# Own head's last rows, norms ahead of the K split, and the value sums copied by ScalarE

**Profile.** One profiled execution on the slowest core, in us unless ns is written; L12 is line 12 of the kernel. 1 busy time (PEld: TensorE's weight loads), 2 busy tenths in 40 slices (PEclk: granted clock), 3 DMA queues, 4 the chain that ended last, 5 costly groups with the idle time before them and its releaser, 6 DMA issues. The chain is left out here.

```text
span 820.2 us, 15693 instructions; the slowest of 8 cores (813.6 to 820.2 us)
## 1 busy us (share of the span) xinstructions
PE 739.7 (90%) x5635; PEld 697.7 (85%) x5635; DVE 566.3 (69%) x1045; ACT 469.5 (57%) x1008; POOL 448.2 (55%) x642
## 2 busy tenths in 40 slices
PE   3989999999999999999999999977678989999876
PEld 2889899899999999998999999975667878988865
DVE  2666676777677776767676766635466999889773
ACT  3666667676677667676686776422233445647330
POOL 4684675674674755865757748222114547676330
PEclk9899999999999999999999999999797999999999
DMA  5342231232342233323242422100325315332000
GB/s 148 83 106 51 71 91 53 70 89 53 73 94 73 71 67 55 64 53 70 44 71 46 64 46 39 19 5 1 71 90 159 96 50 181 100 132 78 1 1 13
DMA packets 43944, 56.22 MB, mean 69 GB/s; under 512 B 17430, under 2 KB 29402, under 8 KB 43868
## 3 DMA queue, kind: packets, MB, share of 16 engines
q1 hardware_dynamic: 43868, 55.22, 27.5%
HBM read 52.63 MB, written 0.33 MB: 65 GB/s over the span
## 5 line engine op out<-in xcount | busy, mean ns | idle before, releaser
L648 DVE SCALAR_TENSOR_TENSOR xa_kT<-xa_kbank,xa_bk,xa_kT 64x258 fp32r<-64x258 f32 x256 | 124.5, 486 | 71.2 <-ACT xa_kT L511 67.3
L903 PE MATMUL xa_vbank<-xa_v,xa_probsT 128*128 128x68 f32 x1024 | 125.7, 277 | 7.7 <-DVE xa_probsT L658 6.3
L903 PEld LDWEIGHTS xa_vbank<-xa_v,xa_probsT 128*128 128x128 f32 x1024 | 121.1, 194 | 13.4 <-issue 13.0
L511 ACT ACTIVATE xa_kT<-xa_kbank,xa_bk 128x516 fp32r<-128x516 f32 x128 | 88.3, 692 | 57.2 <-PE xa_kbank L858 55.2
L366 POOL TENSOR_TENSOR xa_ctx_lo<-xa_ctx_ring,xa_ctx_hi 128x516 fp32r<-128x516 f32 x64 | 84.4, 1319 | 55.5 <-ACT xa_ctx_hi L495 55.4
L524 ACT ACTIVATE xa_probs<-xa_score,xa_neg_max 128x257 f32<-128x257 f32 x256 | 100.5, 484 | 9.7 <-DVE xa_neg_max L654 9.6
L376 POOL TENSOR_TENSOR xa_q_heads_twice<-xa_wk,xa_head_masks 128x512 fp32r<-128x512 f32 x64 | 68.7, 1093 | 51.1 <-ACT xa_q_hi L506 51.1
L654 DVE TENSOR_REDUCE xa_neg_max<-xa_score 128x2 f32<-128x514 f32 x128 | 82.4, 683 | 2.7 <-PE xa_score L885 2.7
L858 PE MATMUL xa_kbank<-xa_ctx_hi,xa_wk_hi 128*128 128x258 f32 x256 | 80.4, 314 | 4.0 <-DVE xa_kT L648 3.3
L394 POOL TENSOR_TENSOR xa_last_part<-xa_v_last_rows,xa_probs 128x272 f32<-128x272 f32 x64 | 42.1, 658 | 70.8 <-issue 52.6
L871 PE MATMUL xa_vbank<-xa_wv_hi,xa_ctx_hi 128*128 128x256 f32 x256 | 77.9, 304 | 0.1
(11 more groups left out here) (308 smaller groups left out, 2028.3 us busy)
## 6 DMA issues: line engine op xcount, KB each, us to landing
xa_ctx_ring<-in_ctxT SPq DMA_DIRECT2D x64, 258.0 KB, 3.1
xa_v_last_rows<-v_last_dram SPq DMA_DIRECT2D x64, 136.0 KB, 4.2
mo_wv_raw<-in_mo_wv SPq DMA_DIRECT2D x16, 512.0 KB, 4.1
mo_wo_raw<-in_mo_wo SPq DMA_DIRECT2D x16, 512.0 KB, 4.6
xa_o_raw<-xa_o_sum SPq DMA_DIRECT2D x256, 8.5 KB, 1.8
mo_wqk_raw<-in_mo_wqk SPq DMA_DIRECT2D x4, 512.0 KB, 3.9
mo_wv_raw<-in_ff_w SPq DMA_DIRECT2D x4, 512.0 KB, 3.8
x<-in_x SPq DMA_DIRECT2D x14, 128.0 KB, 2.9
```

The lines of the kernel that those rows point to most:

```text
L511: nc.scalar.activation(kT[:, n % 2, c], kbank[c][:, 0:KEY_COLS].unsqueeze(1).to_broadcast([P, 2, KEY_COLS]), ACT.Identity, bias=bk[:, c:c ...
L648: ins = nc.vector.scalar_tensor_tensor(kT[group_rows[1 - half], n % 2, c, half], kbank[c][rows, 0:KEY_COLS], bk[rows, c:c + 1], kT[rows, n ...
L903: ins = nc.tensor.matmul(heads_out[:, gr].rearrange("p j d -> p (j d)"), probsT[:, gr // 2, 2 * kc + gr % 2], v[:, n % 2, kc, heads].rearr ...
```

**Timings so far.**

- time, median of 3: 829.11 us (829.11 to 831.47)
- the profiled execution: time, span: 822.03 us, 820.2 us (slowest core; cores 813.6 to 820.2)
- busy share of the span, TensorE matmul: 90%
- VectorE, ScalarE, GpSimd: 69%, 57%, 55%
- mean granted clock of that core: 0.962
- value sums plus last part, VectorE: 64 of 441 ns, 28.2 us
- last key's part, GpSimd: 64 of 658 ns, 42.1 us
- last value row loads: 64 of 136.0 KB, landing in 4.2 us
- gathers: 256 of 8.5 KB, landing in 1.8 us; a step's four issued in 2.41 us
- TensorE waiting for GpSimd's query heads, 40 to 500 us: 4.9 us

**Reference program.**

```python
x = x + xattn(layernorm(x), ctx, ctx)        # x 64 x 32 x 256, ctx 64 x 257 x 256, 16 heads of 16
x = x + linear_attn(layernorm(x))            # its key maximum runs over all batches
x = x + moe_attn_and_ffn(layernorm(x))
# xattn:
q = proj(query, Wq, bq) / sqrt(16); k = proj(key, Wk, bk); v = proj(value, Wv, bv)
attn = softmax(einsum('bhqd,bhkd->bhqk', q, k))
out = einsum('bhqk,bhkd->bhqd', attn, v) @ Wo.T + bo
```

**Patch.** The last key's value row is laid out by head position and loaded so that each partition holds only its own head's values of the 4 groups (68 columns for 272); GpSimd multiplies it into an extra slot of `o_sum`. ScalarE copies the value sums from their bank into the other slots, in place of VectorE's add. The gathers bring both parts, and VectorE adds them once a tile ahead of the reciprocal. The norms of a tile's fourth step stand ahead of the K split instead of behind it; the division stands behind the K split as before.

```diff
--- before.py
+++ after.py
@@ -120,12 +120,12 @@
         CTX_PARTS = 3
         ctx_hi, ctx_lo = (sb("xa_ctx_" + n, [P, CTX_PARTS, CH, KEY_COLS], F32R) for n in ("hi", "lo"))
         ctx_last = sb("xa_ctx_last", [P, CH, BATCH])
-        v_last = sb("xa_v_last", [BATCH, HEADS, VALUE_COLS])
-        v_last_rows = sb("xa_v_last_rows", [P, BPT, HEADS, VALUE_COLS])
-        last_part = sb("xa_last_part", [P, 2, GROUPS, GROUP_HEADS, VALUE_COLS])
-
-        o_sum = sb("xa_o_sum", [P, SUM_SLOTS, GROUP_HEADS, GROUPS, VALUE_COLS])
-        o_raw = sb("xa_o_raw", [P, 2, GROUP_HEADS, GROUPS, VALUE_COLS])
+        v_last = sb("xa_v_last", [BATCH, GROUP_HEADS, GROUPS, VALUE_COLS])
+        v_last_rows = sb("xa_v_last_rows", [P, BPT, GROUPS, VALUE_COLS])
+
+        LAST_PART = GROUP_HEADS
+        o_sum = sb("xa_o_sum", [P, SUM_SLOTS, GROUP_HEADS + 1, GROUPS, VALUE_COLS])
+        o_raw = sb("xa_o_raw", [P, 2, 2, GROUP_HEADS, GROUPS, VALUE_COLS])
         inv_sum = sb("xa_inv_sum", [P, GROUP_HEADS, GROUPS])
         stats = sb("xa_stats", [P, NORM_SLOTS, 2, 6])
         var_eps, half_var, guess, product = (sb("xa_" + n, [P, NORM_SLOTS, 2]) for n in ("var_eps", "half_var", "guess", "product"))
@@ -192,6 +192,7 @@
         pT_copied = [sem(f"xa_pT_copied{c}") for c in range(2)]
         last_weighed, o_summed, inv_ready, o_ready, o_divided, values_set = (
             sem("xa_" + n) for n in ("last_weighed", "o_summed", "inv_ready", "o_ready", "o_divided", "values_set"))
+        parts_added = sem("xa_parts_added")
         o_gathered = [sem(f"xa_o_gathered{b}") for b in range(BPT)]
         o_turned, oT_copied, x_biased, out_ready, x_updated = (sem("xa_" + n) for n in ("o_turned", "oT_copied", "x_biased", "out_ready", "x_updated"))
         yn_ready, yn_turned, ynT_copied = sem("xa_yn_ready"), sem("xa_yn_turned"), sem("xa_ynT_copied")
@@ -253,6 +254,11 @@
         def weight_head(n):
             return n // BPT - FIRST_WEIGHT_TILE
 
+        def wait_gathered(engine, n):
+
+            if n >= SUM_SLOTS:
+                engine.wait_ge(o_gathered[(n - SUM_SLOTS) % BPT], 16 * GROUP_HEADS * ((n - SUM_SLOTS) // BPT + 1))
+
         block = ctx.enter_context(nc.Block())
 
         @block.sync
@@ -270,7 +276,8 @@
             def load_row(n):
                 if n >= BPT:
                     sp.wait_ge(last_weighed, n - BPT + 1)
-                sp.dma_start(v_last_rows[:, n % BPT].rearrange("p h d -> p (h d)"), g.v_last_dram[n:n + 1, :].partition_broadcast(P)).then_inc(row_loaded[n % BPT], 16)
+                sp.dma_start(v_last_rows[:, n % BPT].rearrange("p g d -> p (g d)"),
+                             g.v_last_dram[n].unsqueeze(1).to_broadcast([GROUP_HEADS, SEQ, GROUPS * VALUE_COLS])).then_inc(row_loaded[n % BPT], 16)
 
             def gather_heads(n):
 
@@ -278,8 +285,10 @@
                 if b == 0 and t >= 2:
                     sp.wait_ge(o_divided, t - 1)
                 sp.wait_ge(o_summed, n + 1)
+                sp.wait_ge(last_weighed, n + 1)
                 for j in range(GROUP_HEADS):
-                    sp.dma_start(o_raw[SEQ * b:SEQ * (b + 1), t % 2, j], o_sum[SEQ * j:SEQ * (j + 1), n % SUM_SLOTS, j]).then_inc(o_gathered[b], 16)
+                    both = slice(j, LAST_PART + 1, LAST_PART - j)
+                    sp.dma_start(o_raw[SEQ * b:SEQ * (b + 1), t % 2, :, j], o_sum[SEQ * j:SEQ * (j + 1), n % SUM_SLOTS, both]).then_inc(o_gathered[b], 16)
 
             def load_x(t):
                 if t >= X_SLOTS:
@@ -301,7 +310,7 @@
             sp.dma_start(bv[:, :], io["xa_bv"]).then_inc(late_loaded, 16)
             load_batch(BPT)
             sp.wait_ge(last_copied, 1)
-            sp.dma_start(g.v_last_dram, v_last[:, :, :].rearrange("p h d -> p (h d)")).then_inc(last_stored, 16)
+            sp.dma_start(g.v_last_dram, v_last[:, :, :, :].rearrange("p j g d -> p j (g d)")).then_inc(last_stored, 16)
             load_batch(BPT + 1)
             sp.wait_ge(last_stored, 16)
             for n in range(BPT):
@@ -388,11 +397,9 @@
             def weigh_last(n):
                 pool.wait_ge(row_loaded[n % BPT], 16 * (n // BPT + 1))
                 pool.wait_ge(probs_ready, GROUPS * (n + 1))
-                if n >= 2:
-                    pool.wait_ge(o_summed, n - 1)
-                wide = [P, GROUPS, GROUP_HEADS * VALUE_COLS]
-                nc.gpsimd.tensor_tensor(last_part[:, n % 2].rearrange("p g j d -> p g (j d)"), v_last_rows[:, n % BPT].rearrange("p (g j) d -> p g (j d)", g=GROUPS),
-                                        probs[:, n % 2, :, KEYS - 1:KEYS].to_broadcast(wide), ALU.mult).then_inc(last_weighed, 1)
+                wait_gathered(pool, n)
+                nc.gpsimd.tensor_tensor(o_sum[:, n % SUM_SLOTS, LAST_PART], v_last_rows[:, n % BPT],
+                                        probs[:, n % 2, :, KEYS - 1:KEYS].to_broadcast([P, GROUPS, VALUE_COLS]), ALU.mult).then_inc(last_weighed, 1)
 
             def split_own(own, i):
 
@@ -409,7 +416,7 @@
             for n in range(2):
                 ins = nc.gpsimd.memset(v[:, n], 1.0)
             ins.then_inc(values_set, 1)
-            nc.gpsimd.memset(v_last[:, :, :], 1.0).then_inc(values_set, 1)
+            nc.gpsimd.memset(v_last[:, :, :, :], 1.0).then_inc(values_set, 1)
             refine_rstd(0, slice(0, EARLY), slice(0, 1))
             split_ctx(0)
             split_ctx(1)
@@ -516,6 +523,11 @@
                     act.wait_ge(values_set, 2)
                 nc.scalar.activation(v[:, n % 2, :, :, 0:HEAD_DIM], vbank[:, :].rearrange("p (c h d) -> p c h d", c=CH, h=HEADS), ACT.Copy).then_inc(v_copied, 1)
 
+            def copy_heads(n):
+                act.wait_ge(o_ready, n + 1)
+                wait_gathered(act, n)
+                nc.scalar.activation(o_sum[:, n % SUM_SLOTS, 0:LAST_PART].rearrange("p j g d -> p g j d"), heads_out, ACT.Copy).then_inc(o_summed, 1)
+
             def exps(n, c):
                 act.wait_ge(max_ready, 2 * n + c + 1)
                 if c == 0 and n >= 2:
@@ -575,6 +587,8 @@
                 if real:
                     exps(n, 0)
                     exps(n, 1)
+                if 0 < n <= BATCHES:
+                    copy_heads(n - 1)
                 if n + 2 < BATCHES:
                     round_k(n + 2, 0)
                     round_k(n + 2, 1)
@@ -657,21 +671,17 @@
                 dve.wait_ge(pT_ready, 2 * n + 2)
                 nc.vector.tensor_copy(probsT[:, 1], ptrans[:, :]).then_inc(pT_copied[1], 1)
 
-            def sum_heads(n):
-                dve.wait_ge(o_ready, n + 1)
-                dve.wait_ge(last_weighed, n + 1)
-                if n >= SUM_SLOTS:
-                    dve.wait_ge(o_gathered[(n - SUM_SLOTS) % BPT], 16 * GROUP_HEADS * ((n - SUM_SLOTS) // BPT + 1))
-                nc.vector.tensor_tensor(o_sum[:, n % SUM_SLOTS].rearrange("p j g d -> p g j d"), heads_out, last_part[:, n % 2], ALU.add).then_inc(o_summed, 1)
-
             def divide(t):
                 for b in range(BPT):
                     dve.wait_ge(o_gathered[b], 16 * GROUP_HEADS * (t + 1))
                 if t > 0:
                     dve.wait_ge(o_turned, t)
-                nc.vector.reciprocal(inv_sum[:, :, :], o_raw[:, t % 2, :, :, HEAD_DIM]).then_inc(inv_ready, 1)
+                both = o_raw[:, t % 2].rearrange("p a j g d -> p a (j g d)")
+                nc.vector.tensor_tensor(both[:, 0], both[:, 0], both[:, 1], ALU.add).then_inc(parts_added, 1)
+                dve.wait_ge(parts_added, t + 1)
+                nc.vector.reciprocal(inv_sum[:, :, :], o_raw[:, t % 2, 0, :, :, HEAD_DIM]).then_inc(inv_ready, 1)
                 dve.wait_ge(inv_ready, t + 1)
-                nc.vector.tensor_tensor(o_rows[:, :].rearrange("p (g j d) -> p j g d", g=GROUPS, j=GROUP_HEADS), o_raw[:, t % 2, :, :, 0:HEAD_DIM],
+                nc.vector.tensor_tensor(o_rows[:, :].rearrange("p (g j d) -> p j g d", g=GROUPS, j=GROUP_HEADS), o_raw[:, t % 2, 0, :, :, 0:HEAD_DIM],
                                         inv_sum[:, :, :].unsqueeze(3).to_broadcast([P, GROUP_HEADS, GROUPS, HEAD_DIM]), ALU.mult).then_inc(o_divided, 1)
 
             def add_out(t):
@@ -759,7 +769,8 @@
                     split_k(n, c)
             dve.wait_ge(last_projected, 1)
             dve.wait_ge(values_set, 2)
-            nc.vector.tensor_copy(v_last[:, :, 0:HEAD_DIM], ptrans[0:BATCH, 0:DIM].rearrange("p (h d) -> p h d", h=HEADS)).then_inc(last_copied, 1)
+            nc.vector.tensor_copy(v_last[:, :, :, 0:HEAD_DIM].rearrange("p j g d -> p g j d"),
+                                  ptrans[0:BATCH, 0:DIM].rearrange("p (g j d) -> p g j d", g=GROUPS, j=GROUP_HEADS)).then_inc(last_copied, 1)
             normalize_x(1)
             for n, t, b in tile_steps():
                 real = n < BATCHES
@@ -785,15 +796,8 @@
                 if b == 2 and is_tile(t - 1):
                     dve.wait_ge(x_updated, t)
                     find_stats([t - 1], 1, t + EARLY)
-                if 0 < n <= BATCHES:
-                    sum_heads(n - 1)
```

(12 more changed lines are left out.)

**Forecast.** TensorE, busy 97.4 of 100 us, was taken to bound the cross-attention stage; -8, -2 and +10 us sum to about zero, nearly -1 with fewer row bytes, giving 828 us, range 819 to 836.

**Effect.** New time over old: 1.028, so slower.

The changed kernel takes 852.21 us in the median of 4 executions, against 829.11 us; the ratio is 1.028 with a 95% interval of 1.016 to 1.041 (executions in which one die ran disturbed are left out of the ratio). It is slower. The profiled execution took 849.27 us with a span of 847.5 us on the slowest core.

The account below looks back on a forecast made before the run.

Parts of the forecast that it names:

- the norms in front: Tile's fourth step, VectorE: norms ahead of the K split fill idle time waiting for ScalarE's rounded K; about 8 us back.
- GpSimd's shorter product: Product cut from 272 to 68 columns saves some 0.4 us a batch; perhaps 2 us of TensorE's query-head waits go.
- the add: Extra 272-column VectorE add ahead of the reciprocal, once a tile: 0.44 us reaches TensorE, part of 10 us over 15 tiles.
- a wider gather: Gather with twice the bytes ahead of the reciprocal: estimated 0.2 us a tile reaches TensorE, part of the 10 us.
- the one for the second norm: TensorE's weight loads wait 3.5 us for the second norm; counted in the about 8 us given back.
- The one for the probability copy: TensorE waits 5.8 us for VectorE's copy of the transposed probabilities; counted in the about 8 us given back.
- ScalarE's copy: Copy of the value sums costs about the 441 ns of VectorE's sum and fits in ScalarE's 50.1 us of K-bank waits.
- the forecast's way to a slower time: Issue of the four gathers, 2.41 us, grows with the second part and adds 0.5 us a tile, ending at 836 us.

**Why the prediction was wrong.**

Forecast were 828 us (819 to 836) and no change, from three terms: -8 us for the norms in front, -2 us for GpSimd's shorter product, +10 us for the add and a wider gather. Measured were 852.2 against 829.1 us.

**The main cause** is two delays of VectorE, each of which stalls TensorE once a tile: the norms in front of the K split (the VectorE work that TensorE's next K bank waits for), and the add in front of the reciprocal. By the times each is worth about half, and behind the stalls comes a lower clock that cost more than the stalls themselves. The norms ahead of the K split cost 10.8 us alone (839.8 against 829.0 us; 95% interval of the ratio 1.007 to 1.015); the rest of the change without them costs 11.1 us (840.0 us; 1.007 to 1.022), and without its add it costs nothing that can be seen (827.3 us), so the add is 12.7 us. The two sum to 21.9 us of the 23.1, though the intervals are too wide to show that they add up.

**The norms in front of the K split: predicted 8 us back, measured 11 us lost. This is the step that failed**, in its words "with the norms in front, they fill much of the idle time in which VectorE waits for ScalarE's rounded K". The idle time was there, 1.07 us ahead of the split; but the norms were not ready to fill it, and the two take 1.8 us (0.68 and 1.12 us in one tile of the kernel before), more than it holds. They need GpSimd's inverse deviations, the end of a chain of 12 small instructions of three Newton steps (rounds that refine the inverse root of the variance) that starts in the step before. With the K split in front, the split hid that chain: in all of 40 to 500 us VectorE waited for it once, 0.7 us. With the norms in front VectorE waited 18.0 us in 14 places (the move alone; 27.3 us with the whole change), and then the norm ran 1.11 us beside GpSimd's spreading of the query heads, against 0.67 us in the same tile before. The split, the one thing that TensorE needed, came behind both. Of the two waits that the 8 us were made of, the one for the second norm (3.5 us) did vanish, but it was a wait of the weight loads, which run beside the matmuls: the matmuls had waited for that norm once, for 0.5 us. The one for the probability copy (5.8 us) fell to 2.6 us with the move alone, and to 4.8 us with the whole change, whose later division brings part of it back (all from 40 to 500 us). In their place stood 9.3 us of waits for the K split with the move alone.

**The add ahead of the reciprocal: predicted 10 us, measured 12.7.** That nothing hides it was right: taking it out took 6.6 us of idle time from TensorE, which is 15 times its 0.44 us. The other terms were not: the wider gather landed in the same 1.8 us, so the 0.2 us a tile put down for it cannot be seen, and the rest of what the add costs is lost clock (10.7 us less without it), which the forecast did not have. (These two are from the profiled executions, which differ by 16.0 us; the medians differ by 12.7.) That 10 came near 12.7 is in part luck. And a part of the mechanism was missing. The multiply behind the reciprocal went from 0.42 to 1.09 us because it now started while GpSimd was in its split of a context batch. With GpSimd held there until the division is done, the multiply took 424 to 426 ns in all 16 tiles and the time fell from 840.0 to 823.4 us. The hold also gives 5.4 us without the change, so some 11 us of its 16.6 undo the change's own cost. The Trainium skill, SBUF — State Buffer, section "Who interferes with whom", says that VectorE and GpSimd share a pair of ports, that a VectorE instruction with two inputs in SBUF contends with a GpSimd instruction that reads it, and: "Issue order, not op shape, decides who blocks." The trace agrees: the multiply took 0.42 us where VectorE started 0.02 us ahead (321.65 and 321.67), 1.55 us where it started 0.01 us behind (159.30 and 159.29), in one and the same kernel.

**ScalarE's copy: predicted free, and it is.** It takes 0.41 to 0.44 us, VectorE's sum took 441 ns; ScalarE's idle time ahead of the K rounding fell from 50.1 to 22.3 us and took it in. With the copy in place, the norms behind the split and no add, the kernel is at 0.998 of before, with the interval across 1. The gather's issue, the forecast's way to a slower time, grew from 2.41 to 2.52 us and is no cause.

**GpSimd's shorter product: predicted 2 us.** TensorE's wait for the query heads fell from 4.9 to 3.5 us, near the forecast and too small to see in the time.

**The clock was not in the sum at all.** The forecast took a wait of TensorE to cost what it lasts. In the changed kernel 1.38 us of idle time within 4 us was followed by some 8 us in which the granted clock was 0.50 to 0.70. The table gives, for each kernel, the start of the last division, TensorE's idle time up to it, and the lost clock, (1 - granted clock) x 2 us summed over stretches of 2 us; all from 40 us on, in us, in the mean of the 8 cores of the profiled execution.

| kernel | last division | idle | lost clock |
|---|---|---|---|
| before | 541.4 | 21.6 | 3.4 |
| whole change | 564.9 | 32.0 | 15.6 |
| norms in front alone | 554.1 | 26.5 | 11.5 |
| the change, norms behind the split | 557.8 | 26.7 | 14.7 |
| the same without the add | 540.0 | 20.1 | 4.0 |
| norms behind the split, GpSimd held until the division | 536.9 | 18.1 | 1.7 |

The first column less the other two is 516 to 517 us in every row, so the stage is longer by what TensorE idles and by what its clock loses, and by next to nothing else. The kernel before was profiled at 822.0 us, 7 us under its median, so differences against its row come out larger than those of the medians. The whole change added 10.4 us of idle time and 12.2 us of lost clock to a stage that is 23.5 us longer. The idle time of the two delays adds up (4.9 and 5.1 us apart, 10.4 together); the lost clock does not (8.1 and 11.3 apart, 12.2 together). That the waits come first is seen on the core where the lost clock grew least (core 3: 5.1 to 8.5 us): its stage is still 18.0 us longer, with 13.2 us more of idle time. That the clock follows the waits rather than chance is argued from the table, where the kernels with clearly more idle time lose more clock; no run changed the clock without the waits. The amount is not set by the sum of idle time: with the norms behind the split, one core idled 26.1 us and lost 5.2 us of clock, another idled 25.1 us and lost 23.9 us. The Trainium skill, TensorE: Matmul & The Clock Gate, section "What's actually happening", has it that TensorE's default is the throttled state and that activity releases it; the order seen here, idle first and 0.50 behind it, agrees.

What stays open: why the same idle time costs one core 5 us of clock and another 24; and how the time of a stall divides between the waiting for GpSimd's Newton steps and the norm's own 1.11 us. No run took one of them away alone.

**What to carry to other kernels.**

An idle stretch of an engine can be filled only by work whose inputs are ready there: ahead of moving an instruction forward, look up when its last input is made, and keep what the bounding engine waits for in front of anything that might wait itself. Where the bounding engine is 97% busy, work added on a short chain back to it is paid in full, and the stalls can be paid again, or more than once again, as clock behind them. Where a short VectorE instruction on that chain is long in some tiles and short in others, look at what GpSimd began just ahead of it; ordering the two with one wait was worth 5.4 us to the kernel before, more than any part of the change.

**What the runs showed of the hardware.**

- On core 2 of five of the kernels a 128x256 multiply of VectorE took 0.42 us, or 0.86 to 1.55 us where GpSimd's 128x516 subtraction of 1.27 to 1.49 us had begun, and it then ended 0.27 to 0.29 us behind it; where the multiply started first, even by 0.01 us (256.79 and 256.80 us in the kernel before), it kept its 0.42 us and the subtraction took 1.37 to 1.57 us.
- Over the stage, on each of the 8 cores in the profiles of all 8 kernels here, the start of the last division less TensorE's idle time less the lost clock was 515 to 521 us: those two account for nearly all of the differences.
- With the hold, the later stages ran at a lower granted clock on most cores: from 560 to 700 us it was 0.72 to 0.77 on six cores of the kernel before with the hold, against 0.89 to 0.93 on all eight without. Over all their fast executions the mean clock of the cores was 0.951 with the hold and 0.960 without. Why is not known; the gain of the hold stands net of it.
